# TensorE's order in the last two thirds of a DLRM tower, and one short move per tile given to ScalarE's queue

## The diff under test

TensorE's order is written anew from the end of the masks on: all late picks stand ahead of the first products' end, each tile's layer-1 steps 2 to 4 stand together, layer 2 of tile 2 is ahead of the last transposes and of the last products, and layer 3 of tile 2 and step 0 of layer 1 of tile 3 stand between the two parts of the last products. The filling matmuls (`warm`) are 9 and 5 in place of 3 and 3. ScalarE's order follows. In the last two tiles one of the four short moves goes out on ScalarE's queue; GpSimd issues one move of the last tile in place of two.

```diff
--- before.py
+++ after.py
@@ -21,6 +21,8 @@
 MASKS = 7
 RING = 6
 WARM = 4
+WARM_COPIES = 9
+WARM_MOVES = 5
 
 
 def pair_layout(nf):
@@ -144,6 +146,7 @@
         gram_act = sem("gram_act")
         short_in = [sem("short_in_even"), sem("short_in_odd")]
         short_in_pool = sem("short_in_pool")
+        short_in_act = sem("short_in_act")
         h1_done = sem("h1_done")
         h1_ready = sem("h1_ready")
         h1_ready_dve = sem("h1_ready_dve")
@@ -156,8 +159,9 @@
 
         block = ctx.enter_context(nc.Block())
         MOVES = -(-MOVED // (PC - 1))
-        POOL_MOVES = tuple(range(MOVES - 2, MOVES))
-        SP_MOVES = [tuple(range(MOVES))] * (TILES - 1) + [tuple(range(MOVES - 2))]
+        POOL_MOVES = range(MOVES - 1, MOVES)
+        ACT_MOVES = range(MOVES - 2, MOVES - 1)
+        SP_MOVES = [tuple(range(MOVES))] * (TILES - 2) + [(*range(MOVES - 2), MOVES - 1), tuple(range(MOVES - 2))]
 
         TURN_AFTER = {1: 1, 2: 2, 3: 3, 4: 4, 5: 5, 7: 6, 8: 7, 9: 8}
         EARLY = len(TURN_AFTER)
@@ -473,32 +477,35 @@
             last_pair_to_xt(0, 1)
             last_pair_to_xt(1, 2)
             act.wait_ge(small_in, 32)
+
             spread_part(0, 0)
+            act.wait_ge(late_half_picked, 1)
+            last_pair_to_xt(2, 4)
             spread_part(0, 1)
-            to_xt(10)
             spread_part(1, 0)
             spread_part(1, 1)
+            to_xt(10)
             relu1(0)
+            relu2(0)
             to_xt(12)
-            act.wait_ge(late_half_picked, 1)
-            last_pair_to_xt(2, 4)
+            keep_y(0)
+            relu1(1)
             spread_part(2, 0)
             spread_part(2, 1)
-            relu1(1)
+            move_short(act, 2, ACT_MOVES, short_in_act)
+            relu2(1)
+            keep_y(1)
             to_xt(14)
-            relu2(0)
-            keep_y(0)
-            relu2(1)
+            relu1(2)
             to_xt(16)
-            relu1(2)
+            relu2(2)
             spread_part(3, 0)
+            keep_y(2)
             spread_part(3, 1)
-            keep_y(1)
-            relu2(2)
+            move_short(act, 3, ACT_MOVES, short_in_act)
             act.wait_ge(h1_done, TILES)
             act.activation(h1[:, (TILES - 1) % 2, 0:N1 // 2].rearrange("p k b -> p (k b)"),
                            ps_t[:, 0, 0:N1 // 2].rearrange("p k b -> p (k b)"), ACT.Relu).then_inc(h1_ready, 1)
-            keep_y(TILES - 2)
             act.wait_ge(h2_done, TILES)
             act.activation(h2[:, (TILES - 1) % 2, 0], ps_h2(TILES - 1, 0), ACT.Relu,
                            bias=b2_sb[:, 0:1]).then_inc(h2_ready, 1)
@@ -657,6 +664,8 @@
                         pe.wait_ge(gram_act, 2 * PARTS * (t + 1))
                     if i == 2:
                         pe.wait_ge(short_in[t % 2], 16 * sum(len(SP_MOVES[u]) for u in range(t % 2, t + 1, 2)))
+                        if t >= TILES - 2:
+                            pe.wait_ge(short_in_act, 16 * len(ACT_MOVES) * (t - TILES + 3))
                         if t == TILES - 1:
                             pe.wait_ge(short_in_pool, 16 * len(POOL_MOVES))
                     for n in range(N1):
@@ -720,59 +729,48 @@
 
             late = [(u, c) for u, (k, first, end) in enumerate(UNITS) if k == PAIRS - 1 and first
                     for c in range(first, end)]
-
-            def late_pick(n):
-                last = pick_half(*late[n], 1)
+            for n, (u, c) in enumerate(late):
+                last = pick_half(u, c, 1)
                 if n == len(late) - 1:
                     last.then_inc(late_half_picked, 1)
-
-            late_pick(0)
-            late_pick(1)
-            products(0, 0)
-            products(0, 1)
+                if n >= 1 and n < 5:
+                    part, quarter = divmod(n - 1, 2)
+                    products(0, part, quarter * PART // 2, (quarter + 1) * PART // 2)
+            layer1(0, 0, 1)
             turn(9)
-            products(1, 0, 0, PART // 2)
-            layer1(0, 0, 1)
+            products(1, 0)
+            layer1(0, 1, 2)
+            products(1, 1)
             turn(10)
-            layer1(0, 1, 2)
-            products(1, 0, PART // 2, PART)
-            products(1, 1)
-            layer1(0, 2, 3)
+            layer1(0, 2, PC + 1)
             turn(11)
-            layer1(0, 3, 5)
-            late_pick(2)
-            late_pick(3)
             layer1(1, 0, 1)
+            layer2(0)
+            layer1(1, 1, 2)
             turn(12)
-            late_pick(4)
-            late_pick(5)
-            layer1(1, 1, 3)
+            layer3(0)
+            layer1(1, 2, PC + 1)
             products(2, 0)
+            layer1(2, 0, 1)
             products(2, 1)
+            layer2(1)
             turn(13)
-            layer1(1, 3, 5)
+            layer1(2, 1, 2)
+            layer3(1)
             turn(14)
-            layer2(0)
-            layer1(2, 0, 1)
-            layer3(0)
-            layer1(2, 1, 2)
+            layer1(2, 2, PC + 1)
             turn(15)
-            layer1(2, 2, 3)
-            layer2(1)
             turn(16)
-            layer1(2, 3, 4)
+            layer2(2)
             turn(17)
-            layer1(2, 4, 5)
             products(3, 0)
+            layer1(3, 0, 1)
+            layer3(2)
             products(3, 1)
-            layer1(3, 0, 1)
-            layer3(1)
-            warm(3)
+            warm(WARM_COPIES)
             layer1(3, 1, 2)
-            layer2(2)
-            warm(3)
-            layer1(3, 2, 5)
-            layer3(2)
+            warm(WARM_MOVES)
+            layer1(3, 2, PC + 1)
             layer2(3)
             layer3(3)
```

## The computation

```python
e = jnp.stack([tbl_0[ids[:, 0]], ..., tbl_25[ids[:, 25]]], axis=1)       # 512 x 26 x 128
combined = jnp.concatenate([dense[:, None, :], e], axis=1)               # 512 x 27 x 128
interactions = jnp.einsum('bfd,bgd->bfg', combined, combined)
z = jnp.concatenate([dense, interactions[:, iu0, iu1]], axis=1)          # upper triangle, 351 pairs
h = jnp.concatenate([z, dense], axis=1)                                  # 512 x 607
h = jnp.maximum(h @ W_top1 + b_top1, 0.0)                                # 512 x 512
h = jnp.maximum(h @ W_top2 + b_top2, 0.0)                                # 512 x 256
y = h @ W_top3                                                           # 512 x 1
```

## The kernel as it stood

| | |
|---|---|
| median of 3 runs | 111.54 us (111.12 to 111.65) |
| profiled execution | 111.12 us, span 109.3 us |
| PE busy | 103.0 us, 94% of the span, granted clock 1.0 |
| DVE, ACT, POOL busy | 72.3, 62.2, 66.8 us |
| L254 POOL, the gathers | x64, 1011 ns each, 64.7 us; idle before them 20.7 us |
| L293 DVE, spreading into `gram` | x64, 217 ns each |
| L295 DVE, spreading into `side` | 0.31 to 0.33 us each |
| L664 PE, layer 1 | x96 of 128x128, 12.8 us |
| PE busy from 78 to 90 us | 12.0 of 12.0 us |

### Its profile

One profiled execution on the slowest core, in us unless ns is written; L12 is line 12 of the kernel. 1 busy time (PEld: TensorE's weight loads), 2 busy tenths in 40 slices (PEclk: granted clock), 3 DMA queues, 4 the chain that ended last, 5 costly groups with the idle time before them and its releaser, 6 DMA issues.

```text
span 109.3 us, 2670 instructions
## 1 busy us (share of the span) xinstructions
PE 103.0 (94%) x1058; PEld 89.7 (82%) x1058; DVE 72.3 (66%) x150; ACT 62.2 (57%) x144; POOL 66.8 (61%) x74
## 2 busy tenths in 40 slices
PE   4999999999999999999999999959999999979992
PEld 4757787888888887999988989939998999869980
DVE  5689999999999999993299497002990321960011
ACT  4393144998992964847296694512994044962030
POOL 3777777777877777777777777777777600021000
PEclk9999999999999999999999999999999999999999
DMA  0799999665375899222121222211222100001000
GB/s 24 241 264 274 276 255 259 187 195 172 94 224 139 205 365 343 75 53 62 53 57 48 73 67 58 65 50 48 66 59 68 48 24 6 0 0 28 0 0 1
DMA packets 8103, 12.36 MB, mean 113 GB/s; under 512 B 2354, under 2 KB 3788, under 8 KB 8091
## 3 DMA queue, kind: packets, MB, share of 16 engines
q1 hardware_dynamic: 5978, 7.98, 25.9%
q0 software_dynamic: 2112, 4.22, 15.1%
HBM read 11.98 MB, written 0.00 MB: 110 GB/s over the span
## 4 chain that ended last, share of the span: by engine, by line
POOL 38%; PE 29%; issue 12%; DVE 9%; DMA 7%; SPq 2%; ACT 0%
POOL rows L254 38%; PE ps L664 8%; PE ps_g L635 6%; DVE gram L293 6%; PE ps L684 5%; PE ps_t L664 4%; DMA gram<-side 3%; PE ps_t L609 2%; DVE side L295 2%; DMA rows<-tbl,ids_sb 2%; SPq L198 2%; PE ps_g L684 2%; DMA ids_sb<-ids 2%; PE ps L697 1%; PE ps L534 1%
## 5 line engine op out<-in xcount | busy, mean ns | idle before, releaser
L254 POOL DMA_INDIRECT rows<-tbl,ids_sb x64 | 64.7, 1011 | 20.7 <-issue 19.2
L315 DVE TENSOR_SCALAR masks<-pick_ids,row_no 125x1024 fp32r<-125x1024 f32 x42 | 29.7, 764 | 0.1
L293 DVE COPY gram<-ps_g 26x64 f32<-26x64 f32 x64 | 13.9, 217 | 16.7 <-PE ps_g L635 15.7
L566 PE MATMUL ps_g<-masks,table_hi 125*128 125x512 f32 x56 | 22.3, 399 | 0.0
L568 PE MATMUL ps_g<-masks,table_lo 125*128 125x512 f32 x56 | 21.9, 391 | 0.0
L293 ACT COPY gram<-ps_g 26x64 f32<-26x64 f32 x64 | 13.5, 210 | 9.5 <-PE ps_g L635 8.6
L402 ACT CAST table_hi<-table 125x1024 fp32r<-125x1024 f32 (+1 forms) x11 | 11.2, 1018 | 12.1 <-DMA table<-tbl 7.0
L423 ACT COPY xt<-ps_t 128x512 f32<-128x512 f32 (+1 forms) x12 | 13.3, 1105 | 5.3 <-PE ps_t L609 5.3
L635 PE MATMUL ps_g<-xt 128*64 128x54 f32 x512 | 16.0, 223 | 0.2 <-DVE side L295 0.2
L635 PEld LDWEIGHTS ps_g<-xt 128*64 128x64 f32 x512 | 15.4, 138 | 0.9 <-issue 0.4
L664 PE MATMUL ps<-gram,w_sb 128*128 128x128 f32 x96 | 12.8, 279 | 1.3 <-DMA gram<-side 1.3
(11 more groups left out here) (63 smaller groups left out, 122.3 us busy)
## 6 DMA issues: line engine op xcount, KB each, us to landing
table<-tbl SPq DMA_DIRECT2D x20, 224.0 KB
rows<-tbl,ids_sb POOLq DMA_INDIRECT x64, 3.7
w_sb<-w_pairs SPq DMA_DIRECT2D x1, 1024.0 KB, 8.6
table<-tbl SPq DMA_DIRECT2D x20, 26.0 KB
h<-w_dense SPq DMA_DIRECT2D x1, 512.0 KB, 4.9
w_sb<-w SPq DMA_DIRECT2D x1, 512.0 KB, 9.6
dense_sb<-dense SPq DMA_DIRECT2D x1, 256.0 KB, 6.2
table<-tbl SPq DMA_DIRECT2D x2, 112.0 KB
```

Of the source, the lines that this page charges most:

```text
L254: pool.indirect_dma_start(out=rows[:, g % RING, f - a, :], out_offset=None, in_=tables[f], in_offset=bass.IndirectOffsetOnAxis(ap=ids_sb[: ...
L293: copy(gram[Q * q:Q * q + NF - 1, t % 2, :, of_part].rearrange("p c (a s) -> p c a s", a=2), block_j[:, G0 + q::NQ])
L315: dve.tensor_scalar(masks[:, w % MASKS], pick_ids[:, 2 * k:2 * k + 2], row_no[:, w:w + 1], None, ALU.is_equal).then_inc(masks_ready, 1)
L566: pe.matmul(ps, table_hi[:, u % SPLIT_SLOTS, i, c - first], masks[:, w % MASKS, i], start=(c == 0), stop=False)
```

## Timing with the edit

Run time went up by 5.0%.

The changed kernel takes 117.0 us (116.6 to 117.47) against 111.57 us for the kernel before: ratio 1.0498, 95% interval 1.044 to 1.0556. It is slower by about 5%, and outside the forecast range. The profiled execution took 116.97 us, with a span of 115.2 us against 109.3 us.

The account below looks back on a forecast made before the run. TensorE was taken to set the pace up to the last products, level with the gathers. Sum: 111.5 + 3.7 for their later start + 0 for the tail, less 0.4 for waits perhaps counted twice, 114.8 us; range 111.2 to 116.4.

Parts of the forecast that it names:

- the sum for the start of the last products: Ahead of the last products: added work and new waits, less waits that go, start them at about 94 instead of 90.29, 3.7 us later.
- More work ahead of the last products: On TensorE before the last products: layer 2 of tile 2, layer 3 of tile 1, a layer-1 step and a bare copy; 3.2 us.
- The third item: Before the last transposes, not behind them: one step of layer 1, counted as about 0.9 us more TensorE work.
- Waits that would go: TensorE ahead of the last products: the 1.3 us wait for tile 1's short moves goes, and about 1 us of smaller ones.
- New waits: Ahead of the last products: tile 2's moves land near 88 while TensorE wants them at 86; tile 0 loses about 1 us.
- The further discount of 0.4 us: In the sum for the whole kernel: 0.4 us taken off for waits that may be counted twice.
- The wait behind tile 2's products: Products end about 81.4; 2.4 us spreading, three SyncE issues and a last move land near 88, wanted at 86.
- The waits of tile 0: In tile 0: about 1 us lost, since ScalarE copies the late half before it spreads.
- The tail: From the last products on: nearly level, 0 in the sum; second part 0.9 us later, against layer 3's 0.53 and 0.3 us gained.
- ScalarE's share of the moves: Short moves issued on ScalarE's queue: saves little, as SyncE still has two.
- The other side: Grouped order hides all moves and spreads; start stays at 90, tail gains 0.8, time 110.7 us; chance of faster 0.13.

## Review

### Why the prediction was right in its direction and too small in its size

Main cause, as measured: the new order of TensorE's work makes the last tile's products start at 96.24 us in place of 90.22, while the tail behind them keeps its length (18.96 against 19.08 us). With most of that order put back, ScalarE's order of work with it, and ScalarE's moves kept, they start at 90.50 and the kernel takes 111.59 us, 1.0043 of the kernel before; the changed kernel is at 1.0498. So the order is about nine tenths of the loss. Inside it, the late place of tile 2's products is the largest part shown by a single edit: moved ahead of layer 1's steps 2 to 4 of tile 1, they bring 1.0498 down to 1.0303 (114.87 us).

- Direction and place. The forecast was slower, 114.8 us, because TensorE sets the pace up to the last products and was given more work ahead of them. That held. 117.0 us lies 0.6 above the range (111.2 to 116.4).
- The step that failed is the sum for the start of the last products: forecast 3.7 us later, measured 6.02. It counted 3.2 us of work and about 3 us of new waits, less 2.3 of waits that go. In each of the three it was short, by 0.85, 0.7 and 0.5 us, and that is most of the difference:
  - More work ahead of the last products, forecast 3.2 us, was 4.05 us of busy time. Layer 2 of tile 2 and layer 3 of tile 1 were counted rightly: 2.3 us forecast, 2.42 measured. The third item, 0.9 us for a step of layer 1 of tile 2, is no added work, since this step stands ahead of the last products in both kernels. In its place stood a cost that the forecast put at nothing: the instructions that were already there took 1.6 us longer in the new order. In the late picks and the first products alone it is 0.9 us. In the kernel before, eight matmuls of late picks take 1.04 us (66.67 to 67.71) and the first products end at 55.59. Sixteen matmuls more would bring that to 57.67, and the changed kernel is there at 58.57.
  - Waits that would go, forecast 2.3 us (1.3 for tile 1's moves and about 1 of smaller ones). TensorE was idle for only 1.76 us in this stretch of the kernel before, and 1.35 of it was the wait for the moves, so at most 0.4 us of smaller waits could go.
  - New waits, forecast about 3 us (2 for tile 2 and 1 for tile 0), were 3.72. Those of the two tiles together were 3.0, as forecast (1.29 and 1.71). The difference is the wait of 0.72 us for the copy behind the last transposes. The forecast named this copy, with 0.60 us, but its sum of 3.2 us (1.79, 0.53 and 0.9) leaves it out.
- Added up, 4.05 less 1.76 plus 3.75 of idle time gives the measured 6.0 us. The further discount of 0.4 us for waits counted twice had no ground.
- The wait behind tile 2's products. These were forecast to end at 81.4 and ended at about 83.6. The forecast had TensorE wait there for the short moves, from 86 to 88. What released TensorE was a relu, after 1.10 us, and the relu stood behind ScalarE's own issue of a move, 1.55 us, which was in no term. But the moves were as late: SyncE began its last issue for tile 2 at 87.77, and in the three kernels where TensorE did wait for such a move it went on 1.85 to 2.1 us after that point. By this estimate the moves landed at about 89.6, just when TensorE wanted them at 89.61. So the forecast had this path right in kind, and 1.6 us too early. With the relu free, as when ScalarE's moves were taken back, the moves are what TensorE waits for.
- The waits of tile 0, forecast about 1 us, were 1.71 in the profiled execution (0.34, 0.53 and 0.84). The last, for tile 0's relu, which ScalarE makes behind its spreads and a copy, is not firm: in three kernels with the same order up to there it was 0.25 to 0.28 us.
- The tail. It was forecast level, and it is 0.12 us shorter, but its parts are not as forecast. The end of the spreading is held back by 1.08 us (8.26 us behind the start of the last products in place of 7.18), forecast 0.9. Of this, 0.96 us are regained before the last three steps of layer 1 begin, where 0.3 was forecast. Behind them the end gains 0.24 us, where 0.53 was forecast for layer 3. That the total came out level is in part luck.
- The work put ahead, tested alone. With all of it but layer 3 of tile 1 put back, the time fell by 1.0 us (by ratio) to 1.9 us (by span), 1.7 us by the trace. Layer 2 gone from there is 1.89 us, and the step of layer 1 put back behind the transposes hides their last copy, 0.72. But a wait of 0.98 us for VectorE's copy comes between transposes in a row, which layer 2 had filled, and leaves 1.6: part of this work was standing in a wait that the change itself had made.
- ScalarE's share of the moves was said to save little. Wrong: with it taken back the kernel takes 118.5 to 121.0 us, ratio 1.0713, and 118.5 where the clock held. Its issue costs a wait of 1.10 us, but without it TensorE waits 1.81 us for the fourth move from SyncE, and the granted clock fell behind that wait. The Trainium skill, DMA: Bandwidth & Descriptors, Issuing engines are not separate DMA queues, says that starting transfers from several engines only saves the time that a sequencer takes to start them. The trace agrees that this time is what is at stake: 0.71 us for each issue on SyncE, 0.73 and 1.55 us on ScalarE.
- The other side (the grouped order hides all moves and spreads, and the start stays at 90) did not occur: 3.72 us of waits stand ahead of the last products.

Not settled: how the parts add up. Counted from the first late pick to the last products, the late picks put back give 1.2 us, the work ahead 1.7 and tile 2's products early 1.7 (the last two counted from where the edit begins to act), 4.6 us together. With all of them, and the last transposes set between steps of layer 1 again, it is 5.85 us. The wait of 0.98 us between transposes in a row, which is absent there, would fill most of the gap, but the place of the transposes was not tried alone, and neither was ScalarE's order of work. And the second spread of tile 1 began at 66.91 in the changed kernel, 1.35 us after the modelled end of its products, and fed the wait of 0.84 us; in a kernel with the same order up to there it began 0.04 us after that end. What held it is not known.

### What to carry to other kernels

An engine that is busy for 94% of the span still depends on the order of its work. Put the instructions that others wait for (here the products that start spread, move and relu) as early as their inputs allow, and keep independent work to run under that chain. Transposes set in a row wait for the copies between them, unless other work stands there. Before work is moved from a tail into a stage, look whether it filled a wait in the tail at no cost, and count it in full where it goes; but don't count a piece that stands in the stage before and after. Before waits are credited, look up how much idle time the stage has: more than that can't be given back. Count a transfer's issue as time of the engine that issues it, and look for what stands behind it in that engine's queue.

### What the runs showed of the hardware that was not expected

The same matmuls took TensorE longer between matmuls of another kind. In the changed kernel a step of layer 1 takes 0.90 us from its start to the next start between late picks and transposes (58.57 to 59.47), and 1.09 us between two parts of products (80.50 to 81.59). Four matmuls of a late pick between two quarters of products take 0.66 us (52.78 to 53.44), against 0.47 us in a run of picks (50.66 to 51.13). Whether this comes from the number formats, from the width of the weights or from the way the records are modelled was not tried.

In two kernels a wait of 1.8 us near the end was followed by a lower granted clock. With the moves taken back from ScalarE, TensorE waited 1.81 us, the next 4.4 us ran at 0.61 on average, and three steps took 4.57 us in place of 2.94. With late picks and work ahead put back too, it waited 1.82 us; the next 2.4 us ran at 0.79 on average and the 4.6 us behind them at 0.50, the lower level of 1.2 GHz. The waits of up to 1.10 us there in the changed kernel, and 1.35 us in the kernel before, showed no drop. In other executions of both kernels the mean clock stayed at 0.999 to 1.0, so it does not always come; their waits are not on record. The Trainium skill, TensorE: Matmul & The Clock Gate, Part 1: The HAM clock gate, says that the clock has just the two levels, 1.2 and 2.4 GHz; the stretches at 0.50 and 1.00 agree.

The first transfer that ScalarE issued in the changed kernel took 1.55 us of its queue, the second 0.73 us (1.54 and 0.73 in the kernel with the work ahead put back, 1.32 and 0.72 in the one with most of the order put back). SyncE's took 0.71 us at the median. Why the first is longer was not tried.
